# GNN kernel: setup spread over the first node stage, x kept in SBUF, transposes one step ahead

## Chip, cores, metric

One core of a Trainium2 chip. The metric is the time of the whole program on the device in microseconds (us), the median of the runs shown.

## What is computed

Two layers of a graph network on 6250 nodes of 160 channels (64 scalars, 32 vectors of three components) and 200000 edges, sorted by `dst`. Each layer normalises the nodes, projects them to messages' inputs (`lin`) and to a skip term (`skip`), weighs them per edge by a small network on the edge's features, sums them by node and adds a gated result to x. Cut to what matters here:

```python
h = relu(layernorm(x))                        # node stage, first half
s, v = h[:, :64] @ lin_s, h_v @ lin_v         # table of the edge stage
skip = h[:, :64] @ skip_s, h_v @ skip_v
w = act(edge_attr_64 @ fc1) @ fc2             # edge stage
agg = segment_sum(products(w, gathered(s, v), edge_vector))
pre = agg @ out + skip                        # pre-activation, summed in DRAM (acc)
x = x + concat(silu(pre_s), sigmoid(gate) * pre_v)   # next node stage, first half
```

The vector of an edge in layer 0 is `edge_attr_3` divided by its length (`rhat`).

## The kernel before

The program is a row of stages, each a block of its own for all engines with a barrier between: setup (`setup_phase`, L190), node stage 0 (`node_phase`, L478), edge stage 0, node stage 1, edge stage 1, node stage 2 (`build`, L1723).

**Setup.** It makes what later stages need. SP (L243 to L294) loads `dst`, four chunks of edge vectors, the node attribute `attr_c`, and then 78 small pieces of weights; it ends with four stores of `rhat`. VectorE (L336) reduces `dst` to the first and last node of each quarter of a group of edges (L342), TensorE transposes these (L331), VectorE reduces again (L350), and ACT sends the result through DRAM (`spans`, L314) back to all partitions (`ends_row`, L316). From that come the windows of the edge stages (L365 to L422). For each chunk, VectorE squares, sums, inverts and scales the edge vectors (L356 to L363), with ACT's square root between (L323). Last, VectorE scales the weights (L444 to L451).

**Node stages.** Ten steps of 640 nodes (128 partitions times 5 tiles of nodes; the last has 98 partitions). Stage 0 only projects, stage 1 combines and projects, stage 2 only combines. In a step VectorE sums the accumulators (`summed`, L586), gates (`gated`, L601), centres (`centred`, L617), sums the squares (`spread`, L629) and normalises (`normed`, L637); ACT takes the sigmoid (L677), the squares (L684), the square root (L691), copies the transposes out of PSUM (`turned`, L693) and the projections too (`copied`, L704). TensorE transposes seven blocks of a step (L748 to L750), waits for `turned`, and then projects each of the 5 tiles by two matmuls, A on all 128 rows (L759) and B on 32 rows (L760); both add into one bank of PSUM. Each matmul of 32-bit numbers is two instructions in the trace.

The order on every engine is written out by hand: VectorE's loop starts at L650, ACT's at L722, TensorE's at L738. SP (L513) loads x and the accumulators of a step two steps ahead into three buffers, stores the new x (L534) to DRAM in stages 1 and 2, and the projections (L541). In stages 1 and 2 x is loaded again from DRAM. GpSimd (POOL, L557) zeroes three of the four accumulators of layer 0 in 18 parts during node stage 0 (L178).

**Edge stages.** 200 groups of 1000 edges. Their first instructions read the table, the scaled weights and the windows; the first scatter of edge stage 0 waits for the zeroing.

## Time and profile before

| | us |
|---|---|
| median of 3 runs (5871.48 to 5880.36) | 5875.28 |
| profiled execution | 5872.49 |
| its span in the trace | 5870.6 |

The profile shows one execution by engine: PE (TensorE matmuls), PEld (its weight loads), DVE (VectorE), ACT, POOL (GpSimd), SP. Over the span PE is busy for 87%, DVE for 72%, POOL for 73%, ACT for 50%. A name like L759 is a line of the kernel. A line of a timeline gives start, duration, engine, line, operation, written and read tiles and the count; in square brackets stands how long the engine was idle before, and what released it. PEclk is the granted clock of TensorE, 1.00 for 2.4 GHz and 0.50 for 1.2 GHz. SPq, ACTq and POOLq are the queues that issue transfers.

### The profile page before, as it was taken

The page shows a single profiled execution, that of the slowest core. Times are in us where ns is not written, and L with a number is a line of the kernel's source. Part 1 is how long each engine was busy: PE and PEld are TensorE (multiplying, and loading weights), DVE is VectorE, ACT ScalarE, POOL GpSimd, SP SyncE. Part 2 cuts the span into 40 slices and gives each one's busy share as a digit, 9 for nine tenths or more (in the row PEclk, how much of TensorE's full clock was granted, in tenths as well). Part 3 has the DMA queues.
Part 4 walks back from the last instruction along what each step waited for, and adds up shares of the span by engine and source line. Part 5 has one row for each costly group of instructions (what it writes and reads, how often), then busy time and mean ns, then how long its engine had stood idle before and what let it go on. Part 6 is the DMA issues. An engine that isn't in the chain of part 4 may idle for free. (4 is left out here: it accounts for less than half of the span.)

```text
span 5870.6 us, 166023 instructions
## 1 busy us (share of the span) xinstructions
PE 5104.9 (87%) x54556; PEld 4208.3 (72%) x54556; DVE 4241.3 (72%) x9987; ACT 2921.7 (50%) x8715; POOL 4278.8 (73%) x3229
## 2 busy tenths in 40 slices
PE   2799999999999999999999994788888888888884
PEld 1488888888888888888888872466666666666663
DVE  5377777777777777777777765477676676776776
ACT  1277777777777777777777763222222222222221
POOL 0068888888888888888888881377777777777773
PEclk9599999999999999999999995699999999999997
DMA  5267676766766666666667667344444444444445
GB/s 186 78 130 129 118 118 117 120 119 120 119 118 117 117 118 118 117 118 118 120 120 119 119 97 221 93 102 101 100 103 100 100 102 100 101 102 100 101 101 164
DMA packets 669452, 683.37 MB, mean 116 GB/s; under 512 B 216418, under 2 KB 599946, under 8 KB 669394
## 3 DMA queue, kind: packets, MB, share of 16 engines
q0 software_dynamic: 309856, 303.73, 34.8%
q1 hardware_dynamic: 359284, 378.14, 22.3%
q10 hardware_dynamic: 254, 0.83, 0.0%
q8 instruction: 24, 0.39, 0.0%
q14 instruction: 34, 0.28, 0.0%
HBM read 457.05 MB, written 225.31 MB: 116 GB/s over the span
## 5 line engine op out<-in xcount | busy, mean ns | idle before, releaser
L1093 POOL DMA_INDIRECT acc<-e_outs,e_slot x1600 | 2736.4, 1710 | 709.0 <-issue 273.7
L1128 POOL DMA_INDIRECT e_xg<-table,e_idx x1600 | 1531.1, 957 | 704.8 <-issue 512.8
L1150 PE MATMUL psum<-fc,e_hid 64*125 64x224 f32 x3200 | 820.1, 377 | 78.0 <-ACT e_hid L1375 71.7
L1225 PE MATMUL psum<-e_mapped,e_same 125*125 125x194 f32 x3200 | 739.9, 353 | 11.5 <-ACT e_outs L1428 5.8
L1415 ACT ACTIVATE e_mapped<-psum 125x448 f32<-125x448 f32 x800 | 434.7, 543 | 545.8 <-PE psum L1213 545.8
L1150 PEld LDWEIGHTS psum<-fc,e_hid 64*125 64x125 f32 x3200 | 529.4, 184 | 226.0 <-issue 219.5
L1491 ACT ACTIVATE e_agg_sb<-psum 128x480 f32<-128x480 f32 x200 | 114.1, 570 | 1131.7 <-PE psum L1316 1113.4
L1225 PEld LDWEIGHTS psum<-e_mapped,e_same 125*125 125x125 f32 x3200 | 498.9, 186 | 239.7 <-issue 193.3
L1671 DVE TENSOR_TENSOR e_msg<-e_xg,psum 125x1024 f32<-125x1024 f32 x200 | 244.2, 1221 | 587.7 <-DMA e_xg<-table,e_idx 302.8
L1156 PE MATMUL psum<-e_xw,e_hot 64*125 64x160 f32 x3200 | 649.3, 323 | 0.0
L1199 PE MATMUL psum<-ident,e_msg 125*128 125x125 f32 (+1 forms) x4800 | 646.5, 270 | 0.0
L1299 PE MATMUL psum<-fc,e_hid 64*125 64x256 f32 x3200 | 443.6, 420 | 219.6 <-DVE e_msg L1680 219.6
L1554 DVE TENSOR_TENSOR e_msg<-e_wts,e_xg 125x256 f32<-125x256 f32 x400 | 168.4, 421 | 641.1 <-ACT e_xg L1399 641.1
L1199 PEld LDWEIGHTS psum<-ident,e_msg 125*128 125x128 f32 (+1 forms) x4800 | 548.3, 143 | 104.4 <-issue 104.4
L1408 ACT ACTIVATE e_turned<-psum 128x250 f32<-128x250 f32 x1600 | 617.8, 386 | 0.0
L1210 PE MATMUL psum<-out_s,e_turned 96*125 96x96 f32 x3200 | 613.7, 273 | 1.5 <-ACT e_turned L1408 1.5
L1213 PE MATMUL psum<-map_yz,e_turned 128*125 128x64 f32 x3200 | 612.3, 273 | 0.0
L1211 PE MATMUL psum<-map_q,e_turned 128*125 128x64 f32 x3200 | 569.7, 260 | 0.0
L1393 ACT ACTIVATE e_wts<-psum 125x448 f32<-125x448 f32 x800 | 434.6, 543 | 239.0 <-PE psum L1150 238.1
L1316 PE MATMUL psum<-e_msg,e_same 125*32 125x64 f32 (+2 forms) x22400 | 550.4, 255 | 1.2 <-DVE e_msg L1680 1.2
L1316 PEld LDWEIGHTS psum<-e_msg,e_same 125*32 125x32 f32 x22400 | 490.9, 111 | 79.6 <-issue 66.0
L1299 PEld LDWEIGHTS psum<-fc,e_hid 64*125 64x125 f32 x3200 | 350.3, 202 | 258.7 <-issue 244.4
(167 smaller groups left out, 10278.4 us busy)
## 6 DMA issues: line engine op xcount, KB each, us to landing
e_ef<-in_ef SPq DMA_DIRECT2D x400, 250.0 KB
e_keyrow<-in_src_row SPq DMA_DIRECT2D x200, 500.0 KB
e_row_of<-in_dst_row SPq DMA_DIRECT2D x400, 125.0 KB
nodes_acc<-acc SPq DMA_DIRECT2D x54, 480.0 KB, 6.8
acc<-e_outs,e_slot POOLq DMA_INDIRECT x1600, 3.8
e_xg<-table,e_idx POOLq DMA_INDIRECT x1600
acc<-e_win_outs SPq DMA_DIRECT2D x200, 96.0 KB
e_xw<-table SPq DMA_DIRECT2D x400, 40.0 KB
```

Source lines behind the costliest of these rows:

```text
L1093: pool.indirect_dma_start(k.acc[layer][j % ACCS], bass.IndirectOffsetOnAxis(ap=slot[b][:, j:j + 1], axis=0), outs[b][:, j, :], None, compu ...
L1128: pool.indirect_dma_start(xg[b][:, j, :], None, k.table[layer], bass.IndirectOffsetOnAxis(ap=idx_in[b][:, j:j + 1], axis=0)).then_inc(gath ...
L1150: return nc.tensor.matmul(w_ps[q % 2][0:P, j * WCOLS:(j + 1) * WCOLS], hid[b][half:half + 64, cols:cols + P], fc2[half:half + 64, 0:WCOLS] ...
L1156: return nc.tensor.matmul(x_ps[0:P, m * CH:(m + 1) * CH], hot[b][half:half + NEAR, cols:cols + P], xw[b][half:half + NEAR, :], start=True, ...
L1199: ins = nc.tensor.transpose(turned_ps[j][0:size, c * P:(c + 1) * P], msg[b][:, 2 * q + j, lo:lo + size], k.ident[0:P, 0:P])
L1210: nc.tensor.matmul(to[:, 0:96], turned[j][0:96, 0, :], out_s[:, :], start=True, stop=True)
L1211: nc.tensor.matmul(to[:, 96:160], turned[j][:, 1, :], k.map_q[layer][:, :], start=True, stop=True)
L1213: ins = nc.tensor.matmul(to[:, 160:224], turned[j][:, 2, :], k.map_yz[layer][:, :], start=True, stop=True)
L1225: ins = nc.tensor.matmul(sums_ps[0:P, j * SUMS:(j + 1) * SUMS], same[b][:, 2 * q + j, :], row, start=True, stop=True)
L1299: ins = nc.tensor.matmul(all_w_ps[0:P, col:col + SIGNED], hid[b][rows, t * P:(t + 1) * P], fc2[rows, :], start=True, stop=True)
L1316: ins = nc.tensor.matmul(agg_ps[QUARTER * q:QUARTER * (q + 1), to:to + cols], hots[b][:, 2 * q + t, comp, :], msg[b][:, 2 * q + t, of:of + ...
L1408: nc.scalar.activation(turned[j][:, 1:3, :].rearrange("c m e -> c (m e)"), turned_ps[j][:, P:3 * P], ACT.Copy).then_inc(turned_ready, 1)
```

## The change

The setup block is gone. Its work is a class `Setup` whose pieces are called within the loops of node stage 0. SP loads `dst`, the first x, the 14 pieces of layer 0's projection weights and the chunks of edge vectors; POOL issues the other weights, `spans`, `ends_row` and `attr_c`, and only then the zeroing, one part for each step. VectorE runs the memsets and the reductions of `dst` first, the second reductions in step 0, then in odd steps the sums and a quarter of the window arithmetic, in even steps the scaling of a chunk. ACT takes over the squares and the scaling of the weights (35 instructions in steps 6 to 9, after a wait for all weights).

x gets a tile for all ten steps (`x_all`) that lives through the program: node stages 1 and 2 don't load it, stage 1 doesn't store it, and the new x is written in place. TensorE issues the transposes of step n before the projections of step n-1; these come as four A and then four B, and then the fifth pair. ACT's square root of step n moves from the next round into the same one. In the edge stage some tiles now share the space of others (`mapped`), and an unused one is dropped; its instructions stay the same.

```diff
     k.quarter = sb("quarter", [128, GROUPS, 4])
     k.narrow = sb("narrow", [128, 1], INT32)
+    k.x_all = sb("x_all", [128, STEP_COUNT, NB, CH])
...
-    k.x1 = nc.dram_tensor("x1", [P, NT * CH], FP32).ap()
...
+    def sync_first(self, sp):
+
+        sp.dma_start(self.dst[:, :, :].rearrange("p g j -> p (g j)"), self.dst_col).then_inc(self.dst_in, 16)
+
+    def sync_maps(self, sp):
+
+        sp.wait_ge(self.cleared, 1)
+        for to, of in self.maps_of(0):
+            sp.dma_start(to, of).then_inc(self.maps_in, 16)
+
+    def sync_chunk(self, sp, c):
+
+        sp.dma_start(self.ea[:, c, :], self.ea3[:, self.chunk(c)]).then_inc(self.ea_in[c], 16)
+
+    def sync_rhat(self, sp, c):
+
+        sp.wait_ge(self.unit, c + 1)
+        sp.dma_start(self.k.rhat[:, self.chunk(c)], self.ea[:, c, :]).then_inc(self.stored, 16)
+
+    def sync_last(self, sp):
+
+        sp.wait_ge(self.stored, 16 * CHUNKS)
+
...
+    def gpsimd_first(self, pool):
+
...
+        pool.wait_ge(self.cleared, 2)
+        for l in (0, 1):
...
                     (k.map_q[l][64:128, 32:64], w[l]["out_v"][64:128, :]),
                     (k.map_yz[l][0:64, 0:32], w[l]["out_v"][64:128, :]),
-                    (k.map_yz[l][64:128, 32:64], w[l]["out_v"][64:128, :]),
...
+                pool.dma_start(to, of).then_inc(self.weights, 16)
+                n += 1
...
+            if l == 0:
+                pool.wait_ge(self.ends_out, 8)
+                pool.dma_start(k.spans, self.ends[:, :]).then_inc(self.spans, 16)
+                pool.wait_ge(self.spans, 16)
+                pool.dma_start(self.ends_row[:, :, :].rearrange("p g e -> p (g e)"),
+                               k.spans.rearrange("(o g) e -> o (g e)", o=1).to_broadcast([128, 8 * GROUPS])
+                               ).then_inc(self.spans, 16)
+        for part, lo, hi, col, name, row in WHOLE:
...
+                       by_node[0:whole].rearrange("(n p t) -> p n t", p=128, t=NB)).then_inc(self.weights, 16)
+        pool.dma_start(k.attr_c[0:lanes_of(STEP_COUNT - 1), NT - NB:NT],
+                       by_node[whole:NODES].rearrange("(p t) -> p t", t=NB)).then_inc(self.weights, 16)
+        self.n_weights = n + 2
...
+    def tensor_first(self, pe):
+
+        nc, k, PART = self.nc, self.k, self.PART
+        pe.wait_ge(self.mask, 5)
+        pe.wait_ge(self.ends_ready, 8)
+        for c in range(8):
+            for part in (0, 1):
+                ins = nc.tensor.transpose(k.banks[c][0:PART, part * P:(part + 1) * P],
+                                          self.ends_p[:, c, part * PART:(part + 1) * PART], k.ident[0:P, 0:P])
+            ins.then_inc(self.ends_psum, 1)
+        pe.wait_ge(self.ends_out, 8)
+        pe.wait_ge(self.maps_in, 16 * 14)
+
...
+    def scalar_squares(self, act, c):
+
+        act.wait_ge(self.ea_in[c], 16)
+        if c:
...
+    def scalar_norm(self, act, c):
+
+        act.wait_ge(self.summed, c + 1)
+        if c:
+            act.wait_ge(self.unit, c)
+        self.nc.scalar.activation(self.nrm[:, :], self.ss[:, :], ACT.Sqrt).then_inc(self.norm, 1)
...
+    def scalar_weights(self, act, part, parts):
+
+        if part == 0:
+            act.wait_ge(self.weights, 16 * self.n_weights)
+        for weights, factor in self.scaled_weights()[part::parts]:
+            self.nc.scalar.activation(weights, weights, ACT.Copy, scale=factor)
...
+    def vector_first(self, dve):
+
+        nc, k, PART = self.nc, self.k, self.PART
+        nc.vector.memset(k.maps_a[0][:, :], 0.0)
+        nc.vector.memset(k.maps_b[0][:, :], 0.0).then_inc(self.cleared, 1)
...
+        nc.vector.memset(k.whole[:, :, :], 0.0)
+        nc.vector.memset(k.zero[:, :], 0.0).then_inc(self.cleared, 1)
+        dve.wait_ge(self.dst_in, 16)
+        quarters_of = self.dst[:, :, :].rearrange("p g (h j) -> p (g h) j", h=4)
+        for c in range(8):
+            lo = 2 * PART * (c % 4)
+            nc.vector.tensor_reduce(self.ends_p[:, c, :], quarters_of[:, lo:lo + 2 * PART, :], AX.X,
+                                    ALU.min if c < 4 else ALU.max).then_inc(self.ends_ready, 1)
...
+    def vector_ends(self, dve):
...
+    def vector_sums(self, dve, c):
+
...
+    def vector_step(self, dve, n):
+
+        if n % 2 and n // 2 < CHUNKS:
+            self.vector_sums(dve, n // 2)
+            self.vector_windows(dve, n // 2)
+        if n % 2 == 0 and 0 < n // 2 <= CHUNKS:
+            self.vector_units(dve, n // 2 - 1)
...
-        x = some("x", [128, NB, CH], LOADS)
+        x = [k.x_all[:, n, :, :] for n in range(STEP_COUNT)]
+        setup = None if edges is None else Setup(nc, ctx, k, *edges)
...
             acc = some("acc", [128, ACCS, NB, OUT], LOADS)
-            gate, y, x1 = some("gate", [128, NB, 96]), sb("y", [128, NB, CH]), some("sum", [128, NB, CH])
+            gate, y = some("gate", [128, NB, 96]), sb("y", [128, NB, CH])
...
                 def load(n):
                     b, p = n % LOADS, lanes_of(n)
-                    sp.dma_start(x[b][0:p, :, :].rearrange("p t c -> p (t c)"),
-                                 step_rows(x_in, n)).then_inc(s.loaded[b].semaphore, 16)
+                    if not combine:
+                        sp.dma_start(x[n][0:p, :, :].rearrange("p t c -> p (t c)"),
+                                     step_rows(x_in, n)).then_inc(s.loaded[b].semaphore, 16)
                     for a in range(copies):
                         sp.dma_start(acc[b][0:p, a, :, :].rearrange("p t c -> p (t c)"),
                                      step_rows(k.acc[last][a], n)).then_inc(s.loaded[b].semaphore, 16)
 
-                def store_x1(n):
+                def store_out(n):
                     p = lanes_of(n)
                     s.x1_ready.reached(sp, n + 1)
-                    sp.dma_start(step_rows(x_out, n), x1[n % 2][0:p, :, :].rearrange("p t c -> p (t c)")
-                                 ).then_inc(s.x1_stored[n % 2].semaphore, 16)
+                    sp.dma_start(step_rows(x_out, n), x[n][0:p, :, :].rearrange("p t c -> p (t c)")
+                                 ).then_inc(s.x1_stored.semaphore, 16)
...
+                if setup:
+                    setup.sync_first(sp)
...
+                            if setup and m == 0:
+                                setup.sync_maps(sp)
+                                setup.sync_chunk(sp, 0)
...
-                    if combine and 0 <= n - 1 < STEP_COUNT:
-                        store_x1(n - 1)
+                    if setup and 0 < n < CHUNKS:
+                        setup.sync_chunk(sp, n)
+                    if x_out is not None and 0 <= n - 1 < STEP_COUNT:
+                        store_out(n - 1)
                     if project and 0 <= n - 3 < STEP_COUNT:
                         store_maps(n - 3)
-                for b in (0, 1):
-                    steps = len(range(b, STEP_COUNT, 2))
-                    if combine:
...
+                    if setup and n in range(4, 2 * CHUNKS + 4, 2):
+                        setup.sync_rhat(sp, n // 2 - 2)
...
+                setup.gpsimd_first(pool)
                 zero_past_nodes(pool, k, 0)
-                for copy in range(1, ACCS):
-                    for m in range(ZERO_PARTS):
-                        zero_part(pool, k, 0, copy, m)
+                for part in range((ACCS - 1) * ZERO_PARTS):
+                    if part < STEP_COUNT:
+                        s.normed.reached(pool, part + 1)
+                    zero_part(pool, k, 0, 1 + part // ZERO_PARTS, part % ZERO_PARTS)
...
-                    if n > 1:
-                        s.x1_stored[n % 2].reached(dve, 16 * (n // 2))
-                    tt(x1[n % 2][0:p, :, :], x[b][0:p, :, :], y[0:p, :, :], ALU.add).then_inc(s.x1_ready.semaphore, 1)
+                    tt(x[n][0:p, :, :], x[n][0:p, :, :], y[0:p, :, :], ALU.add).then_inc(s.x1_ready.semaphore, 1)
...
+                    setup.vector_first(dve)
...
+                    if setup and n == 0:
+                        setup.vector_ends(dve)
                     if project and n:
                         normed(n - 1)
                     if project and n < STEP_COUNT:
                         spread(n)
+                    if setup:
+                        setup.vector_step(dve, n)
...
-                if project and 0 <= n - 1 < STEP_COUNT:
-                    root(n - 1)
...
                     if n < STEP_COUNT:
                         squares(n)
+                        root(n)
+                    if setup and n % 2 and n // 2 < CHUNKS:
+                        setup.scalar_norm(act, n // 2)
                     if 0 <= n - 1 < STEP_COUNT:
                         turned(n - 1)
+                    if setup and n % 2 == 0 and n // 2 < CHUNKS:
+                        setup.scalar_squares(act, n // 2)
                     if 0 <= n - 2 < STEP_COUNT:
                         copied(n - 2)
+                    if setup and 0 <= n - 6 < 4:
+                        setup.scalar_weights(act, n - 6, 4)
...
-                for n in range(STEP_COUNT):
+                def transposes(n):
+
                     b, p = n % 2, lanes_of(n)
...
+
+                def projected(n):
+
+                    b, p = n % 2, lanes_of(n)
                     s.turned.reached(pe, n + 1)
-                    for t in range(NB):
-                        m = n * NB + t
-                        bank = k.banks[2 + m % 6]
-                        rows = slice(V_CH * (t % 4), V_CH * (t % 4 + 1))
-                        if m >= 6:
-                            s.copied.reached(pe, m - 5)
-                        nc.tensor.matmul(bank[0:p, 0:MAPS], hT_a[b][:, t, 0:p], maps_a[:, :], start=True, stop=False)
-                        nc.tensor.matmul(bank[0:p, 0:MAPS].rearrange("p (h c) -> p h c", c=V_CH)[:, 4:11:6, :],
-                                         hT_b[b][rows, t // 4, 0:p],
-                                         maps_b[rows, :].rearrange("r (h c) -> r h c", c=V_CH), start=False,
-                                         stop=True).then_inc(s.mapped.semaphore, 1)
+                    for tiles in (range(0, 4), range(4, NB)):
+                        for t in tiles:
+                            m = n * NB + t
+                            if m >= 6:
+                                s.copied.reached(pe, m - 5)
+                            nc.tensor.matmul(k.banks[2 + m % 6][0:p, 0:MAPS], hT_a[b][:, t, 0:p], maps_a[:, :],
+                                             start=True, stop=False)
+                        for t in tiles:
+                            rows = slice(V_CH * (t % 4), V_CH * (t % 4 + 1))
+                            to = k.banks[2 + (n * NB + t) % 6][0:p, 0:MAPS].rearrange("p (h c) -> p h c", c=V_CH)
+                            nc.tensor.matmul(to[:, 4:11:6, :], hT_b[b][rows, t // 4, 0:p],
+                                             maps_b[rows, :].rearrange("r (h c) -> r h c", c=V_CH), start=False,
+                                             stop=True).then_inc(s.mapped.semaphore, 1)
+
+                if setup:
+                    setup.tensor_first(pe)
+                for n in range(STEP_COUNT + 1):
+                    if n < STEP_COUNT:
+                        transposes(n)
+                    if n:
+                        projected(n - 1)
...
-        mapped = two("mapped", [P, G, ROW])
+        mapped_in = two("mapped", [128, G, ROW])
+        mapped = [x[0:P, :, :] for x in mapped_in]
...
-        agg_sb = two("agg_sb", [128, MSG])
-        winT = two("winT", [128, 4, WINDOW])
-        win_outs = two("win_outs", [WINDOW, OUT])
-        moved_in = two("moved_in", [WINDOW, WINDOW])
-        lift_in = two("lift_in", [WINDOW, WINDOW])
+        spare = [x[:, :, :].rearrange("p g c -> p (g c)") for x in mapped_in]
+        agg_sb = [x[:, 0:MSG] for x in spare]
+        winT = [x[:, MSG:MSG + 4 * WINDOW].rearrange("c (m e) -> c m e", m=4) for x in spare]
+        moved_in = [x[:, 1024:1024 + WINDOW] for x in spare]
+        lift_in = [x[:, 1024 + WINDOW:1024 + 2 * WINDOW] for x in spare]
+        win_outs = [x[:, 1024 + 2 * WINDOW:1024 + 2 * WINDOW + OUT] for x in spare]
...
-        setup_phase(nc, k, w, t["ea3"], t["attr"], t["dst_col"])
-        node_phase(nc, k, 0, t["x"], None)
+        node_phase(nc, k, 0, t["x"], None, (w, t["ea3"], t["attr"], t["dst_col"]))
 
         edge_phase(nc, k, 0, t["ef"], t["dst_col"], t["dst_row"], t["src_col"], t["src_row"], k.rhat)
-        node_phase(nc, k, 1, t["x"], k.x1)
+        node_phase(nc, k, 1, None, None)
         edge_phase(nc, k, 1, t["ef"], t["src_col"], t["src_row"], t["dst_col"], t["dst_row"], t["e1"], t["e0"])
-        node_phase(nc, k, 2, k.x1, out)
+        node_phase(nc, k, 2, None, out)
 
```

## Rows read from the trace of the kernel before

**Rows 1.** Busy us by stage (PE, PEld, DVE, ACT, POOL; PEclk, DMA share, GB/s): setup, node stages

```profile
0.00:95.30 95.30, 3.55 (x16) 3.14 (x16) 56.85 (x116) 3.43 (x5) 1.11 (x10) 1.00 0.24 76
...
106.30:242.60 136.30, 117.30 (x270) 59.89 (x270) 37.19 (x69) 35.28 (x107) 0.00 (x0) 0.58 0.50 180
...
3558.00:3732.00 174.00, 119.08 (x270) 60.73 (x270) 98.06 (x134) 75.53 (x189) 0.00 (x0) 0.51 0.61 207
...
5804.00:5870.60 66.60, 0.00 (x0) 0.00 (x0) 42.77 (x50) 7.31 (x11) 0.00 (x0) 0.50 0.77 265
```

**Rows 2.** Timeline from the start: us, duration, engine, line, operation, tiles, idle before

```profile
9.39 3.90 DVE L342 TENSOR_REDUCE ends_p<-dst 125x200 f32<-125x400 int32 x8 [6.83 <-DMA dst<-in_dst_col]
...
15.49 2.62 DVE L350 TENSOR_REDUCE ends<-psum 100x2 f32<-100x250 f32 x8
...
18.15 0.58 ACTq L314 DMA_DIRECT2D spans<-ends  x1
...
24.43 0.36 ACTq L316 DMA_DIRECT2D ends_row<-spans  x1
...
53.06 0.14 DVE L365 CAST trash<-trash_i 128x1 f32<-128x1 int32 x1
...
57.43 0.83 DVE L385 COPY quarter<-ends_row 128x800 f32<-128x800 f32 x1
...
109.27 1.54 PE L759 MATMUL psum<-maps_a,nodes_hT_a 128*128 128x352 f32 x2 [1.15 <-ACT nodes_hT_b L701]
```

**Rows 3.** SP's issues of the setup, and POOL's issues in 96 to 106 us

```profile
2.91 9.74 SPq L250 DMA_DIRECT2D attr_c<-in_attr  x1
...
24.73 0.59 SPq L275 DMA_DIRECT2D maps_a<-in_L_gnn_W_nl  x1
...
L178 POOL DMA_DIRECT2D acc<-zero x18 | 9.5, 534 | 0.0
```

**Rows 4.** Timeline of TensorE, one step of node stage 0, and its last matmuls

```profile
209.52 1.33 PE L748 MATMUL psum<-ident,nodes_h_a 128*128 128x128 f32 x5
...
212.43 1.54 PE L759 MATMUL psum<-maps_a,nodes_hT_a 128*128 128x352 f32 x2 [1.15 <-ACT nodes_hT_b L701]
...
213.90 0.69 PE L760 MATMUL psum<-maps_b,nodes_hT_b 32*128 32x64 f32 x2
...
214.51 1.54 PE L759 MATMUL psum<-maps_a,nodes_hT_a 128*128 128x352 f32 x2
...
234.42 0.59 PE L760 MATMUL psum<-maps_b,nodes_hT_b 32*98 32x64 f32 x2
```

**Rows 5.** Timeline of TensorE, first matmuls of edge stage 0

```profile
256.18 0.73 PE L1150 MATMUL psum<-fc,e_hid 64*125 64x224 f32 x1 [0.68 <-ACT e_hid L1375]
...
256.19 0.89 PE L1156 MATMUL psum<-e_xw,e_hot 64*125 64x160 f32 x2
```

**Rows 6.** Timeline of TensorE and busy time near 187 us, node stage 0

```profile
187.50 0.86 PE L759 MATMUL psum<-maps_a,nodes_hT_a 128*128 128x352 f32 x2 [1.15 <-ACT nodes_hT_b L701]
...
188.65 0.86 PE L759 MATMUL psum<-maps_a,nodes_hT_a 128*128 128x352 f32 x2
...
180.00:190.00 10.00, 8.85 (x26) 4.92 (x26) 1.15 (x3) 3.62 (x11) 0.00 (x0) 0.67 0.01 2
```

**Rows 7.** ACT's groups by line in node stage 1, 3595 to 3680 us

```profile
L677 ACT ACT_TABLE_LOAD x7 | 9.0, 1283 | 0.1
...
L684 ACT ACTIVATE nodes_square<-nodes_cent 128x800 f32<-128x800 f32 x6 | 5.1, 856 | 2.3 <-DVE nodes_cent L627 2.3
...
L677 ACT ACTIVATE nodes_gate<-nodes_acc 128x480 f32<-128x480 f32 x6 | 3.6, 603 | 0.1
```

**Rows 8.** Chain that ended last, node stage 2; then the landing times of one tile

```profile
5820.18 6.06 DMA nodes_acc<-acc
...
5831.48 6.05 DMA nodes_acc<-acc
...
DMA to landing us min/median/max: 4.3/6.8/13.1
```

More of the change, by code:

```diff
@@ new lines, in sem @@
+            return ctx.enter_context(nc.semaphore(f"setup_{name}"))
+        self.EC = EC = GROUPS * G // CHUNKS
+        self.PART = PART = GROUPS // 2
+        self.ea = sb("ea", [P, CHUNKS, EC * 3])
+        self.sq = sb("sq", [P, EC * 3])
+        self.ss, self.nrm, self.inv = (sb(name, [P, EC]) for name in ("ss", "nrm", "inv"))
+        self.dst = sb("dst", [P, GROUPS, G], INT32)
+        self.ends_p = sb("ends_p", [P, 8, 2 * PART])
+        self.ends = sb("ends", [PART, 16])
+        self.ends_row = sb("ends_row", [128, PART, 16])
@@ new lines, in __init__, with chunk, maps_of @@
+        self.dve_step, self.unit, self.stored = sem("dve_step"), sem("unit"), sem("rhat_stored")
+        self.filled, self.mask, self.dst_in = sem("filled"), sem("masks"), sem("dst_in")
+        self.ends_ready, self.ends_psum, self.ends_out = sem("ends_p"), sem("ends_psum"), sem("ends")
+        self.spans, self.last = sem("spans"), sem("last")
+        self.n_maps, self.n_weights = 12, 0
+    def chunk(self, c):
+        return slice(c * self.EC * 3, (c + 1) * self.EC * 3)
+    def maps_of(self, l):
+        a, b, w, t0 = self.k.maps_a[l], self.k.maps_b[l], self.w[l], CH + 96
+        return ((a[0:64, 0:64], w["lin_s"]), (a[0:64, CH:t0], w["skip_s"]),
+                (a[64:96, 64:96], w["lin_v"]), (a[96:128, 96:128], w["lin_v"]),
+                (a[64:96, t0:t0 + 32], w["skip_v"]), (a[96:128, t0 + 32:t0 + 64], w["skip_v"])) + tuple(
+                    part for r in range(0, 128, 32)
+                    for part in ((b[r:r + 32, 0:32], w["lin_v"]), (b[r:r + 32, 32:64], w["skip_v"])))
@@ L284, in _ @@
-            for part, lo, hi, col, name, row in WHOLE:
-                cols = 96 if name == "out_s" else V_CH
-                sp.dma_start(k.whole[lo:hi, part, col:col + cols],
-                             w[1][name][row:row + hi - lo, :]).then_inc(s_weights, 16)
-                n += 1
-            for c in range(CHUNKS):
-                sp.wait_ge(s_unit, c + 1)
-                sp.dma_start(k.rhat[:, c * EC * 3:(c + 1) * EC * 3], ea[:, c, :]).then_inc(s_stored, 16)
-            sp.wait_ge(s_stored, 16 * CHUNKS)
@@ new lines, in gpsimd_first @@
+                    (k.map_yz[l][64:128, 32:64], w[l]["out_v"][64:128, :])):
+                pool.dma_start(to, of).then_inc(self.weights, 16)
+                n += 1
+            for half in (0, 64):
+                for to, of, size in ((W_SS, 0, 64), (W_SV, 64, 64), (W_VV, 128, 32),
+                                     (W_DOT, 160, 32), (W_CROSS, 192, 32)) + (((W_MINUS, 192, 32),) if l else ()):
+                    pool.dma_start(fc2[half:half + 64, to:to + size],
+                                   w[l]["fc2"][:, of:of + size]).then_inc(self.weights, 16)
+                    n += 1
@@ new lines, in gpsimd_first @@
+            if l == 0:
[6 more added lines that the diff above has]
+        for part, lo, hi, col, name, row in WHOLE:
+            cols = 96 if name == "out_s" else V_CH
+            pool.dma_start(k.whole[lo:hi, part, col:col + cols],
+                           w[1][name][row:row + hi - lo, :]).then_inc(self.weights, 16)
+            n += 1
@@ L372, in _ @@
+            nc.vector.tensor_copy(self.iota_p[:, :], self.iota_pi[:, :]).then_inc(self.last, 1)
+            dve.wait_ge(self.spans, 32)
+            dve.wait_ge(self.last, 1)
+            of_quarter = self.ends_row[:, :, :].rearrange("p (g h) e -> p e g h", h=4)
             first, final = of_quarter[:, 0:8, :, :], of_quarter[:, 8:16, :, :]
```

361 lines of the change are left out of this document (137 added, 224 removed).

## The prediction

> **What bounds the kernel now.** I read the busy time by stage first, then the timeline of the setup and of each node stage, then the waits inside one step. The program runs in order: setup, node stage 0, edge stage 0, node stage 1, edge stage 1, node stage 2. The change edits the setup and the three node stages only; the code of the two edge stages stays, so the 5387 us from 242.6 to 3558 and from 3732 to 5804 are taken as unchanged. What is left to win from lies in about 480 us [rows 1].
>
> The setup is a chain of its own: no node work starts before 95.3 us, TensorE is busy for 3.55 us of that and the DMA share is 0.24 [rows 1]. In it the reader should see two queues that wait for issue, not for data: two `attr_c` transfers hold SP from 2.91 to 24.73, and 78 weight transfers follow [rows 3]. The first projection runs at 109.27 [rows 2].
>
> In node stage 0 TensorE sets the pace, at the lower clock. One step is five tiles of A (1.47 us, L759) and B (0.61 us, L760), so 10.4 us, then the transposes (1.76 us from 209.52 to the idle time before 212.43), then 1.15 us of idle time in which ACT copies the transposes out of PSUM: 13.3 us [rows 4]. The granted clock of the stage is 0.58, so mostly the 1.2 GHz level [rows 1]. In node stage 1 the same TensorE step holds, but VectorE is close behind with 98.06 us for ten steps, 9.8 a step [rows 1]. Node stage 2 has no TensorE work; its chain goes from a finished step to the next load, to its landing (6.06 us), to the sums, with 11.30 us for two steps [rows 8].
>
> **Start of stage 0.** After the change no stage border stands between setup and node work. The order on VectorE decides: `dst` lands and its eight reductions end at 13.3 [rows 2], as now. The first centring (x is loaded right behind `dst`) and the second reductions end near 18.1, as now [rows 2]. The round trip of `spans` through DRAM takes 6.28 us (18.15 to 24.43) [rows 2], now on POOL's queue, which by then has issued 18 weight transfers; at 0.534 us each [rows 3] those take 9.6 us, begun right behind the memsets of the first microseconds, so POOL is free by 18. Then `ends_row` must land, and VectorE waits for it inside step 1, with `normed(1)` queued behind it. The trace doesn't show when it landed; bounds are 4.3 us (the quickest landing of an accumulator load [rows 8]) and 9.4 us (`dst`, of like size, from the program's start [rows 2]). I take 6, nearer the lower end, since `ends_row` goes to 128 partitions as the accumulators do. So 30.5, plus 4.7 for the first part of the window arithmetic (53.06 to 58.26 [rows 2], less 0.5 for four small instructions that run before the wait), 3.5 for centring and norm of the next step (VectorE's own 4.5 us a step, from 37.19 over some eight steps [rows 1], less the spread), and 1.76 for transposes: the first projection starts at 41 us instead of 109.27, with 39 to 46 as bounds. TensorE transposes step 1 before it projects step 0, so this wait falls fully on the first projection.
>
> **Steps of stage 0.** The 1.15 us idle time goes, because the projection of step n-1 stands between a transpose and its use. B is now issued for four tiles in a row, on four different groups of 32 rows. Bounds for these four: 2.44 us as now (4 x 0.61 [rows 4]) and 0.61 us (all at once). Edge stage 0 shows two matmuls on different halves of the rows starting 0.01 us apart [rows 5], so I take 0.85, near the lower end. A projection is then 5 x 1.47 + 0.85 + 0.61 = 8.8 us, and a step 10.6 us on TensorE. Into these steps go VectorE's setup work (56.85 us in all [rows 1], less than 6 us a step beside about 4.5 of its own) and on ACT the squares and 35 scalings. They fit under 10.6 us, but not everywhere: `root(n)` now stands ahead of `turned(n-1)` on ACT and waits for VectorE, so here and there `normed` is a little late. Ten projections and eight transposes make 102 us; I add 2 for that. The last projection ends at 41 + 104 = 145 instead of 235.0 [rows 4]; copies, stores and the stage's end behind it (to 242.6) stay. Stage 0 and setup: -90 us, of which 68 is the earlier start and 22 the shorter steps.
>
> Costed at nothing in this part: POOL's 66 weight transfers. 64 x 0.534 with the wait for `spans`, plus `attr_c`, put them between 51 and 71 us (`attr_c` costs between 1 and 22 us, its time on SP [rows 3]); ACT needs them in its step 6, at about 94 us. The cover is some 20 us; past it each us is one on the end. Zeroing of the accumulators moves behind them on POOL, one part a step; the last eight go out near 121 us and are first needed in the edge stage. The four `rhat` stores sit in SP's queue behind map stores whose data are ready later than `unit`, so they hold nobody up; the 22 us that they cost at the end of the setup now lie beside node work.
>
> **Node stage 1.** TensorE's step would be 10.6 here too, but a second chain is longer. From the end of a projection two steps back: last copy on ACT (0.5, estimate), table load and gate (1.28 + 0.60), squares (0.86) [rows 7], then one VectorE round (9.8 [rows 1]), transposes 1.76 and projection 8.8. That is 23.6 us for two steps, 11.8 a step, with semaphores 12. Against 13.3 this gives 9 x 1.3 = 12; the first projection starts later, since it now waits for the norm of step 1 (one VectorE round, 9.8, less the 2.9 of transposes and idle time that were ahead and about 1 for the missing x load), so 6 comes back: -6, with bounds 0 and -14.
>
> **Node stage 2.** A step moves 0.96 MB of accumulators instead of 1.36 with x. For two steps: one issue less (0.4) and a shorter landing, between 4.3 us (the quickest [rows 8], and also 6.06 by volume) and 6.06; I take 4.9, nearer the quick end because the volume says so too. So 1.5 for two steps, 7 for nine, and 1 at the first load: -8, bounds -3 and -13 (VectorE's 42.77 us [rows 1] become the bound).
>
> **Sum.** -90 - 6 - 8 = -104 on a span of 5870.6, which was 5872.5 as a run: 5768.5. The median of the runs shown is 5875.3, 2.8 above the profiled run, so I set 5771. A measurement of this kernel tells about 0.2% (12 us) from no change.
>
> **Rivals.**
> 1. *B doesn't overlap.* Each pair keeps its 0.61. A projection is 10.4, a step 12.2: +15 in stage 0, and half of 1.6 for each of nine steps, +7, in stage 1: 5793. For it: the two instructions of a pair share one row group, and today A and B never overlap [rows 4]. Against it: [rows 5].
> 2. *The setup is not hidden.* `ends_row` lands late, or VectorE's setup pieces make `normed` late in most odd steps: a first projection at 50 and steps of 12 make +9 and +13: 5793. For it: VectorE is in order and `normed(n)` stands behind every piece. Against: 101 us of its work (57 of setup, some 44 of its own) in 145.
> 3. *The clock rises.* Now and then TensorE is granted 2.4 GHz in these stages: at 187.50 a pair A takes 0.86 and tiles are 1.15 apart, in a stretch with a clock of 0.67, and it falls back within 2 us [rows 6]. With the idle time gone it might hold. VectorE would then pace: about 9 a step in stage 0 (-15) and 9.8 in stage 1 (-19): 5737. Against it: before it fell back TensorE was busy without a gap too.
> 4. *POOL starves: slower.* The place is ACT's wait for all weights in step 6. Every weight transfer now goes through POOL while VectorE works; with c us each, they are in at about 36 + 64 c (36 is memsets, the `spans` trip and `attr_c` at its upper bound), and stage 0 ends some 60 later. Stage 0 ends no earlier than now at c = 2.3, and the whole is slower by 12 us at c = 2.7. The row says 0.534, issued while VectorE ran its node step [rows 3]; at five times that (2.67) the kernel comes out about 9 us slower, at six times (3.2) by 43, so 5918. The Trainium skill, SBUF — State Buffer, section "SBUF: two separate sides", holds that DMAs issued from GpSimd starve for descriptors while VectorE runs a two-port mode, and section "A bandwidth-pool intuition that's wrong (but worth ruling out)" gives about 620 ns alone against 3100 ns beside a copy. By that figure, an estimate, c would be near 3 and this rival would hold. The trace speaks against it only for the VectorE instructions that ran there; memsets and plain copies are few in the new stage.
>
> **How the numbers follow.** Forecast 0.54 (own range 5752 to 5790, from the bounds above), rival 1 0.14, rival 2 0.14, rival 3 0.13, rival 4 0.05. The range 5740 to 5806 leaves out rival 4, most of rival 3 and the joint case of 1 and 2. All but rival 4 are faster by far more than 12 us, so faster is 0.95; rival 4 is split into slower 0.04 and, where c lies between 2.5 and 2.7, same 0.01.
>
> **What would show it.** Right: a first L759 successor near 41 us, A tiles 1.47 apart without a gap of 1.15, edge stage 0 beginning near 153, ACT never waiting for the weight transfers, node stage 1 with 12 us a step, node stage 2 near 58 us. Wrong: POOL transfers above 1 us each, VectorE waiting long for `ends_row`, B pairs still 0.61 apart in the groups of four, or edge stages that differ by more than a few us in length.

## The result and the profile after

The changed kernel takes 5730.28 us (median of 4 runs, 5728.89 to 5735.2) against 5877.78 of the kernel before beside it: a ratio of 0.9752, 95% interval 0.9735 to 0.9769. Forecast were 5771 us and a range of 5740 to 5806. The direction was right, the gain of 147 us is larger than the 104 forecast, and the time lies outside the range. The profiled execution took 5731.62 us, its span is 5729.8.

The first fence is the busy time by stage of the changed kernel, cut where SP issues the first transfer of each stage, and two stretches of 10 us at the end of node stage 0 (columns as in [rows 1]; the third number is the length).

```profile
0.00:147.02 147.02, 61.48 (x286) 39.59 (x286) 87.73 (x157) 56.22 (x155) 47.23 (x97) 0.87 0.72 240
147.02:3463.53 3316.51, 3175.74 (x24400) 2689.40 (x24400) 2573.93 (x6806) 2370.36 (x7400) 2737.84 (x1600) 0.99 0.69 117
3463.53:3597.97 134.44, 60.22 (x270) 38.30 (x270) 98.32 (x135) 76.49 (x189) 0.00 (x0) 0.73 0.61 209
3597.97:5669.30 2071.33, 1691.28 (x29600) 1393.96 (x29600) 1428.13 (x2800) 428.76 (x1001) 1529.47 (x1600) 0.97 0.40 100
5669.30:5729.80 60.50, 0.00 (x0) 0.00 (x0) 42.78 (x50) 6.63 (x11) 0.00 (x0) 0.50 0.72 225
...
110.00:120.00 10.00, 10.00 (x59) 5.56 (x57) 0.00 (x0) 6.58 (x22) 3.79 (x8) 1.00 1.00 389
120.00:130.00 10.00, 0.63 (x4) 0.24 (x2) 0.00 (x0) 0.00 (x0) 0.00 (x0) 0.62 1.03 404
```

The same cuts of the kernel before give this table (us):

| stage | before | after | change | forecast |
|---|---|---|---|---|
| setup and node stage 0 | 242.6 | 147.0 | -95.6 | -90 |
| edge stage 0 | 3316.1 | 3316.5 | +0.4 | 0 |
| node stage 1 | 174.1 | 134.4 | -39.7 | -6 |
| edge stage 1 | 2072.3 | 2071.3 | -1.0 | 0 |
| node stage 2 | 65.5 | 60.5 | -5.0 | -8 |

The miss is node stage 1. TensorE is busy there for 60.22 us instead of 119.08 [rows 1] with the same 270 instructions, at a granted clock of 0.73 instead of 0.51. The timeline of TensorE in the changed kernel shows how (A is L833, B is L838, transposes begin with L819):

```profile
44.38 4.01 PE L833 MATMUL psum<-maps_a,nodes_hT_a 128*128 128x352 f32 x8
...
52.67 2.53 PE L833 MATMUL psum<-maps_a,nodes_hT_a 128*128 128x352 f32 x8
...
95.57 1.33 PE L819 MATMUL psum<-ident,nodes_h_a 128*128 128x128 f32 x5 [4.18 <-DVE nodes_h_b L706]
...
97.12 3.25 PE L833 MATMUL psum<-maps_a,nodes_hT_a 128*128 128x352 f32 x8
100.29 0.45 PE L838 MATMUL psum<-maps_b,nodes_hT_b 32*128 32x64 f32 x8
100.67 0.86 PE L833 MATMUL psum<-maps_a,nodes_hT_a 128*128 128x352 f32 x2
101.46 0.43 PE L838 MATMUL psum<-maps_b,nodes_hT_b 32*128 32x64 f32 x2
...
120.25 0.38 PE L838 MATMUL psum<-maps_b,nodes_hT_b 32*98 32x64 f32 x2
...
3495.42 1.33 PE L819 MATMUL psum<-ident,nodes_h_a 128*128 128x128 f32 x5 [68.20 <-DVE nodes_h_b L706]
...
3505.22 1.33 PE L819 MATMUL psum<-ident,nodes_h_a 128*128 128x128 f32 x5 [8.04 <-DVE nodes_h_b L706]
...
3566.99 1.33 PE L819 MATMUL psum<-ident,nodes_h_a 128*128 128x128 f32 x5 [4.06 <-DVE nodes_h_b L706]
...
3578.73 0.64 PE L819 MATMUL psum<-ident,nodes_h_a 98*128 98x98 f32 x5
```

Most steps begin at the 1.2 GHz level (five transposes in 1.33 us, as in [rows 4]) and end at the 2.4 GHz level: four A take 3.25 us, or 4.01, where at 1.47 us each they would take 5.9; the fifth takes 0.86, as in [rows 6]. Of the first six steps of stage 0 every second one stays at the upper level throughout (four A in 2.53 us). In the kernel before a step ran 10.4 us without a gap and stayed at the lower level [rows 4]. TensorE is now ahead and waits for VectorE (`nodes_h_b`) in nearly every step, 2 to 4 us in stage 0 and mostly 3.4 to 4.3 in stage 1. In node stage 1 the nine pitches from the first transposes (3495.42) to the last (3578.73) take 83.3 us, 9.26 a step on average, against 13.34 before; most are 9.8 to 10.8, and the last two are 6.9 and 4.8.

The timeline of the other engines in stage 0 of the changed kernel:

```profile
24.22 0.56 POOL L304 DMA_DIRECT2D setup_ends_row<-spans  x1 [4.53 <-DMA spans<-setup_ends]
...
34.77 0.15 DVE L443 TENSOR_SCALAR setup_iota_m<-setup_iota_p 64x1 f32<-64x1 f32 x1 [8.01 <-DMA setup_ends_row<-spans]
...
42.59 3.95 POOL L309 DMA_DIRECT2D whole<-in_L_gnn_lin_wv  x7
...
49.03 1.05 POOL L316 DMA_DIRECT2D attr_c<-in_attr  x1
...
93.90 0.54 SPq L590 DMA_DIRECT2D table<-nodes_maps  x1
...
109.07 4.71 POOL L178 DMA_DIRECT2D acc<-zero  x9 [2.71 <-DVE nodes_h_b L706]
...
119.30 7.92 SPq L590 DMA_DIRECT2D table<-nodes_maps  x1
...
132.78 1.88 ACT L784 ACTIVATE nodes_maps<-psum 98x352 f32<-98x352 f32 x5 [15.18 <-DMA acc<-nodes_maps]
```

Two things are to be seen. VectorE stands still for 8.01 us until `ends_row` is there, 10.5 us after its issue. And the stage has a tail that nobody forecast: the last projection ends at 120.6, but ACT waits 15.18 us for an earlier store to free a tile of `maps`, while the DMA engines move 389 and 404 GB/s; nine parts of zeroing had gone out at 109.07. The stage ends at 147.

### The profile page after: what moved, and what is told of

It reads as the page before. It is cut to its first block and busy times, and to the rows that moved or that the text cites. A ratio compares the mean times of both kernels' runs of the same rounds, so it can differ in the third digit from the quotient of the medians.

```text
span 5729.8 us, 165972 instructions
## 1 busy us (share of the span) xinstructions
PE 4988.7 (87%) x54556; PEld 4161.2 (73%) x54556; DVE 4230.9 (74%) x9948; ACT 2938.5 (51%) x8755; POOL 4314.5 (75%) x3297
## 5 line engine op out<-in xcount | busy, mean ns | idle before, releaser
L1575 ACT ACTIVATE e_mapped<-psum 128x480 f32<-128x480 f32 x200 | 114.2, 571 | 1130.2 <-PE psum L1400 1082.7
L1309 PEld LDWEIGHTS psum<-e_mapped,e_same 125*125 125x125 f32 x3200 | 498.9, 186 | 242.6 <-issue 192.9
```

What stands on the lines that cost most here:

```text
L1309: ins = nc.tensor.matmul(sums_ps[0:P, j * SUMS:(j + 1) * SUMS], same[b][:, 2 * q + j, :], row, start=True, stop=True)
```

## The experiments

Open were: what lifted the clock (the order of A and B, or the idle time that the transposes ahead took away), what each edit to TensorE's order is worth, what holds the tail of stage 0, and what the kept x brings.

### What lifts the clock

**g_only**, the kernel before with the grouped order alone:

```diff
-for t in range(NB): A(t); B(t)
+for tiles in (range(0, 4), range(4, NB)):
+    for t in tiles: A(t)
+    for t in tiles: B(t)
```

> The kernel before with one edit: each step issues four A, four B, then the fifth A and B. Theory 1 (the order A,B,A,B holds TensorE at the 1.2 GHz level, four A in a row lift it): the granted clock of node stages 0 and 1 rises from 0.61 and 0.51 to about 0.7, a step falls from 13.3 to 8.5-10 us, the whole to about 5805 us. Theory 2 (the 1.15 us idle time between transposes and projections holds it down): the clock stays at 0.61 and 0.51, a step falls only by the 1.6 us by which four B overlap, to 11.8, the whole to about 5847 us.

Measured: 5803.27 us, ratio 0.9858 (0.984 to 0.9876). Busy time of node stages 0 and 1 and the timeline of two steps:

```profile
95.30:196.80 101.50, 56.76 (x270) 33.00 (x270) 43.72 (x80) 36.98 (x110) 10.18 (x19) 0.80 0.76 276
3511.84:3643.00 131.16, 66.57 (x270) 38.13 (x270) 96.09 (x130) 74.47 (x188) 0.00 (x0) 0.71 0.80 274
```

```profile
108.45 4.10 PE L758 MATMUL psum<-maps_a,nodes_hT_a 128*128 128x352 f32 x8 [1.15 <-ACT nodes_hT_b L701]
...
116.15 2.63 PE L758 MATMUL psum<-maps_a,nodes_hT_a 128*128 128x352 f32 x8 [1.15 <-ACT nodes_hT_b L701]
118.71 0.45 PE L763 MATMUL psum<-maps_b,nodes_hT_b 32*128 32x64 f32 x8
```

Theory 1 holds to 2 us. The idle time of 1.15 us is still in every step, and the clock rises. In stage 0 the pitch falls to 6.2 us, below the 8.5 to 10 expected (116.15 to the next step's first A at 122.38), until ACT has to wait 15.56 us for a store, ahead of 144.12, with DMA shares of 1.02 and 1.01 around it (110 to 130 and 130 to 150 us). Node stage 1 takes 135.9 us (3511.84 to 3647.77): this edit alone takes 38.2 us off it, where the whole change takes 39.7.

**b_full** asks whether it is the alternation or B's 32 rows. A and B alternate as before, but the B of the first four tiles of a step covers all 128 rows, against weights with zeros in the 96 others; the fifth B stays on 32:

```diff
-rows = slice(V_CH * (t % 4), V_CH * (t % 4 + 1))
+rows = slice(0, 128) if t < 4 else slice(0, V_CH)
-maps_b[rows, :]
+wide[rows, t % 4, :]
```

> The kernel before, A and B alternating, but each B of the first four tiles runs on all 128 rows, against weights that are zero outside the tile's 32 rows (same columns, same sums; four small copies and a memset at the start of each stage build them). If it is the 32 rows of B that hold the clock down, it rises as in the grouped order: a step of 9.5 to 10.5 us, the whole about 5815 us. If it is the alternation itself, the clock stays at 0.61 and 0.51 and the whole at 5878 us, give or take 10.

Measured: 5801.02 us, ratio 0.9855 (0.9838 to 0.9871), the same as g_only. Node stages 0 and 1, and the timeline:

```profile
95.30:198.11 102.81, 59.89 (x270) 40.27 (x270) 44.66 (x85) 37.18 (x110) 10.19 (x19) 0.89 0.75 273
3515.91:3648.32 132.41, 65.71 (x270) 44.17 (x270) 98.79 (x140) 75.63 (x189) 0.00 (x0) 0.73 0.80 272
```

```profile
110.71 1.49 PE L768 MATMUL psum<-maps_a,nodes_hT_a 128*128 128x352 f32 x2
111.99 0.53 PE L769 MATMUL psum<-nodes_wide,nodes_hT_b 128*128 128x64 f32 x2
112.31 1.49 PE L768 MATMUL psum<-maps_a,nodes_hT_a 128*128 128x352 f32 x2
...
118.83 0.81 PE L768 MATMUL psum<-maps_a,nodes_hT_a 128*128 128x352 f32 x2
119.47 0.33 PE L769 MATMUL psum<-nodes_wide,nodes_hT_b 128*128 128x64 f32 x2
119.64 0.81 PE L768 MATMUL psum<-maps_a,nodes_hT_a 128*128 128x352 f32 x2
```

So it isn't the alternation by itself: with more work for TensorE (zeros) the clock rises. And a pair is shorter at either level: 1.60 us (110.71 to 112.31) at 1.2 GHz against 2.08 [rows 4], and 0.81 at 2.4 GHz against 1.15 [rows 6]. A itself takes 1.28 us until its B starts (110.71 to 111.99), not 1.47. So a change between 128 and 32 rows costs time in which the records count TensorE as busy. Whether the lower level came from the 32 rows themselves or from this hidden time isn't told apart.

**g_off**, the changed kernel with A and B alternating again (the edit of g_only backwards):

> The changed kernel with A and B alternating again; transposes still run a step ahead. Theory 1 (order of A and B): granted clock of node stage 1 back near 0.5, TensorE's step 12.2 us, node stage 1 longer by about 20 us, stage 0 by 20 to 30, the whole about 5780 us. Theory 2 (idle time): the clock stays near 0.73 in node stage 1 and the whole lies within 10 us of 5730.

Measured: 5775.78 us, ratio 0.9806 (0.9789 to 0.9822), as theory 1 has it. Node stage 1 takes 152.8 us (+18.4), stage 0 15.7 more than the changed kernel, a little under the 20 to 30 expected:

```profile
0.00:162.72 162.72, 108.11 (x286) 58.77 (x286) 87.44 (x157) 58.72 (x155) 46.83 (x97) 0.63 0.65 217
...
3481.47:3634.23 152.76, 91.02 (x270) 49.88 (x270) 98.14 (x135) 79.36 (x189) 0.00 (x0) 0.62 0.53 184
```

The clock is not all the way back to 0.51, as theory 1 had it: in some steps it does reach the 2.4 GHz level. So theory 2 holds in part, as gt_off below shows. But the missing gap alone is not enough: from 42.57 to 67.75 us this kernel's TensorE works without idle time, and the clock stays at the lower level (granted 0.50 from 43 to 67 us).

**t_off**, the changed kernel with the transposes directly ahead of their own projections:

```diff
-for n in range(STEP_COUNT + 1):
-    if n < STEP_COUNT: transposes(n)
-    if n: projected(n - 1)
+for n in range(STEP_COUNT):
+    transposes(n)
+    projected(n)
```

> The changed kernel with the transposes of a step directly ahead of its own projections again; A and B stay grouped. Theory 1 (order of A and B): the clock still rises in each step, VectorE still sets the pace, the whole within 12 us of 5730. Theory 2 (idle time): granted clock of node stage 1 back near 0.5, a step of 11.8 us, the whole about 5770 us.

Measured: 5735.14 us, ratio 0.9745 (0.9728 to 0.9761), the same as the changed kernel. In node stage 1 the idle time of 1.15 to 1.30 us is back in the steps, and the clock is still up:

```profile
3461.70:3590.79 129.09, 62.37 (x270) 36.29 (x270) 97.67 (x135) 75.42 (x189) 0.00 (x0) 0.72 0.63 217
```

The stage is 5.3 us shorter than in the changed kernel (129.1 against 134.4): its first projection no longer waits for the transposes of step 1 and starts 34.1 us after the stage's start instead of 43.2. So where VectorE sets the pace, running ahead costs time in this stage; the time of the whole doesn't show it.

**gt_off**, both edits to TensorE's order undone, shows what the transposes ahead are worth at the lower clock:

> The changed kernel without both edits to TensorE's order: A and B alternate, and the transposes stand directly ahead of their own projections. The clock stays near the 1.2 GHz level as in the kernel before, and with TensorE setting the pace the 1.15 us idle time counts again: a step of 13.3 us in both stages instead of the 12 of the kernel that only alternates, so node stage 1 near 170 us, and the whole 15 to 25 us above that kernel's 5776, at 5796. If the idle time costs nothing even then, the whole lies within 6 us of 5776.

Measured: 5797.3 us, ratio 0.9852 (0.9835 to 0.9868). The step is 13.34 us again (69.16 to 82.50), and node stage 1 takes 171.8 us:

```profile
69.16 1.33 PE L819 MATMUL psum<-ident,nodes_h_a 128*128 128x128 f32 x5
...
72.06 1.54 PE L834 MATMUL psum<-maps_a,nodes_hT_a 128*128 128x352 f32 x2 [1.15 <-ACT nodes_hT_b L766]
...
82.50 1.33 PE L819 MATMUL psum<-ident,nodes_h_a 128*128 128x128 f32 x5
```

```profile
3492.06:3663.81 171.75, 119.02 (x270) 60.60 (x270) 98.32 (x135) 75.74 (x189) 0.00 (x0) 0.51 0.48 163
```

Here the clock is all the way back, at 0.51, and TensorE is busy for 119.02 us as before the change, where g_off has 0.62 and 91.02. With A and B alternating, then, the transposes ahead save more than the idle time: in some steps they bring the clock up too. Whether that is due to the missing gap or to the A that now follows the transposes directly isn't told apart.

The four kernels make a table of ratios to the kernel before:

| | transposes ahead | not ahead |
|---|---|---|
| A and B alternate | 0.9806 | 0.9852 |
| grouped | 0.9752 | 0.9745 |

Running ahead is worth 0.0046 (some 27 us, give or take 14) where TensorE sets the pace, and nothing that the whole shows once it doesn't. The two edits don't add up: grouping is worth 0.0054 with the transposes ahead and 0.0107 without. What is left in gt_off is the merged setup with the moved square root, and the kept x: 0.0148, some 87 us. Its setup and stage 0 take 169.1 us, 73.5 less than before, with the old step.

### What holds the tail of stage 0

**zero_early** moves all zeroing right behind the issue of `ends_row` on POOL:

```diff
 pool.dma_start(self.ends_row ...)
+for part in range((ACCS - 1) * ZERO_PARTS): zero_part(pool, k, 0, ...)
...
-for part in range((ACCS - 1) * ZERO_PARTS):
-    if part < STEP_COUNT: s.normed.reached(pool, part + 1)
-    zero_part(pool, k, 0, ...)
```

> The changed kernel with all zeroing of the accumulators issued by POOL right behind the load of ends_row (about 25 us) instead of behind the weights and one part for each step. Theory 3 (the last 27 us of stage 0, after the last projection, wait for DMA: nine parts of zeroing are issued at 109 us and the stores queue behind them): stage 0 ends near 128 us instead of 147, the whole near 5712 us. Rival (the same bytes have to move, so stores, x and weights are late instead): within 6 us of 5730.

Measured: 5734.13 us, ratio 0.9749 (0.9732 to 0.9765): the rival. The wait has only moved: the time from the last projection to the end of the stage falls from 26 to 10 us (137.97 to 148.28), but the last projection ends 17 us later. From the busy time in pieces and ACT's timeline:

```profile
40.00:60.00 20.00, 12.63 (x54) 7.81 (x54) 18.62 (x32) 9.48 (x25) 20.00 (x39) 0.76 1.02 412
...
120.00:140.00 20.00, 15.93 (x74) 9.50 (x74) 4.27 (x9) 10.60 (x33) 0.00 (x0) 0.83 0.44 136
```

```profile
80.95 1.89 ACT L782 ACTIVATE nodes_maps<-psum 128x352 f32<-128x352 f32 x5 [15.98 <-DMA acc<-nodes_maps]
```

The DMA engines are full from 40 us on, the stores of the first steps come late, and ACT waits 15.98 us at 81 instead of 15.18 at 133; later the engines are half empty (0.44).

**win_late** lets the window arithmetic begin in step 3 instead of step 1:

```diff
-if n % 2 and n // 2 < CHUNKS:
-    self.vector_windows(dve, n // 2)
+if n % 2 and 0 < n // 2 <= CHUNKS:
+    self.vector_windows(dve, n // 2 - 1)
```

> The changed kernel with the four parts of the window arithmetic in steps 3, 5, 7, 9 instead of 1, 3, 5, 7, so that VectorE doesn't stand still for ends_row in step 1. VectorE's 8.0 us wait goes and the first projection starts near 36 us instead of 44.4. If VectorE's chain sets the end of stage 0, the whole falls by about 8 us, to 5722; if the DMA tail sets it (theory 3), stage 0 still ends at 145 to 149 and the whole lies within 3 us of 5730.

Measured: 5730.57 us, ratio 0.9741 (0.9724 to 0.9757), but the four runs are 5718.89, 5728.96, 5732.17 and 5733.11, and the profiled one is the first. In it the wait is gone, the first projection starts at 31.09, the stage ends at 138.2, and ACT still waits for a store:

```profile
121.95 1.88 ACT L785 ACTIVATE nodes_maps<-psum 98x352 f32<-98x352 f32 x5 [12.20 <-DMA acc<-nodes_maps]
```

Three of four runs show none of this gain, so the experiment fits the tail as the bound but does not prove it.

**both** puts the two together:

> Early zeroing and the later window arithmetic together. Theory 3: with the DMA tail gone VectorE's chain sets the end, so the second edit now counts: stage 0 ends near 120 us, the whole near 5704. Rival (same bytes): within 6 us of 5730.

Measured: 5731.87 us, ratio 0.9744 (0.9728 to 0.976). ACT's wait for a store grows, since an earlier start meets the zeroing's burst earlier:

```profile
73.32 1.89 ACT L783 ACTIVATE nodes_maps<-psum 128x352 f32<-128x352 f32 x5 [19.98 <-DMA acc<-nodes_maps]
```

Theory 3 in its first form has fallen.

**spread** issues eight of the 18 parts among the weights (one after every five), where the DMA share of the changed kernel was low (0.47 from 25 to 50 us), and the other ten one in each step:

> The changed kernel with the zeroing spread: eight of its 18 parts are issued among the weight transfers (25 to 50 us, one after every five weights), the other ten one in each step. Theory 3, narrowed (what hurts is a burst of zeroing, wherever it stands; the transfers of the stage fit otherwise): no wait of ACT for a store above 5 us, stage 0 ends near 131 us instead of 147, the whole near 5714, a ratio of about 0.972. Rival (the bytes themselves fill the DMA engines from 50 us on): stage 0 ends at 143 to 149, a ratio within 0.001 of 0.9752.

Measured: 5723.06 us, ratio 0.9728 (0.9715 to 0.9742). Its five runs (5722.07 to 5726.41) all lie below the four of the changed kernel, though the intervals of the ratios overlap. The stage and ACT's longest wait for a store:

```profile
0.00:136.18 136.18, 66.09 (x286) 41.48 (x286) 87.30 (x157) 56.23 (x155) 47.40 (x97) 0.86 0.76 259
```

```profile
70.23 1.89 ACT L795 ACTIVATE nodes_maps<-psum 128x352 f32<-128x352 f32 x5 [6.01 <-DMA acc<-nodes_maps]
```

The burst is part of it: the wait falls from 15.18 to 6.01 us and the stage from 147.0 to 136.2, not to the 131 expected. What holds the rest is not shown. It is the fastest version of this study by its median.

**spread_late**, spread and win_late together:

> The spread zeroing together with the later window arithmetic. Theory 3, narrowed: VectorE's chain starts 8 us earlier and sets the end: stage 0 ends near 123 us, the whole near 5706, a ratio of about 0.971. Rival (bytes): a ratio within 0.001 of 0.9752.

Measured: 5727.75 us, ratio 0.9738 (0.9725 to 0.9751), no better than spread. The stage ends at 137.7, and ACT's longest wait for a store is 11.72 us:

```profile
79.37 1.89 ACT L796 ACTIVATE nodes_maps<-psum 128x352 f32<-128x352 f32 x5 [11.72 <-DMA acc<-nodes_maps]
```

Again the earlier start runs into full DMA engines (share 1.02 from 40 to 60 us).

### What the kept x brings

**x_back** puts x's traffic back into stages 1 and 2: a load for each step into tiles that nothing reads, counted in the semaphores that the sums wait for, and the store of stage 1.

```diff
 def load(n):
+    if combine: sp.dma_start(again[b], step_rows(x_again, n)).then_inc(s.loaded[b], 16)
     for a in range(copies): ...
-s.loaded[b].reached(dve, 16 * copies * (n // LOADS + 1))
+s.loaded[b].reached(dve, 16 * (copies + 1) * (n // LOADS + 1))
```

> The changed kernel with x's traffic put back: in node stages 1 and 2 every step also loads 640 rows of x from DRAM (into tiles that nothing reads, and the sums wait for them as before), and stage 1 stores its new x to DRAM. If the kept x is what shortened node stage 2, it takes 66 us again instead of 60.5 (+6); node stage 1 gains at most 2 us, since VectorE paces it. The whole 5736 to 5740. If x's traffic was hidden anyway, both stages keep their lengths within 2 us and the whole stays at 5730.

Measured: 5750.71 us, ratio 0.978 (0.9767 to 0.9793). Node stages 1 and 2:

```profile
3466.85:3603.48 136.63, 60.80 (x270) 38.39 (x270) 98.20 (x135) 76.51 (x189) 0.00 (x0) 0.72 0.77 264
...
5681.30:5748.20 66.90, 0.00 (x0) 0.00 (x0) 42.78 (x50) 6.64 (x11) 0.00 (x0) 0.50 0.77 263
```

Node stage 2 is 6.4 us longer, as expected. Node stage 1 is 2.2 us longer, but the kernels above whose code of this stage is that of the changed kernel spread from 134.3 to 136.4 us there, so these 2.2 us are not clear of chance. The whole lost more than these 9 and more than the 10 expected at most: of the 18.4 us between the two spans 6.5 lie in edge stage 1, whose code is the same in both. Between all kernels of this study that stage takes 2066 to 2083 us, so this part stays open.

## Why the prediction was wrong

**The step that failed** is the term for TensorE: "A projection is then 5 x 1.47 + 0.85 + 0.61 = 8.8 us", with the durations of the lower clock. It paced stage 0 at 10.6 us and, by way of the chain over two steps, node stage 1 at 12. Measured are a clock that rises within most steps and a pace set by VectorE, 9.26 us on average in stage 1. Nor was 1.47 the price of A at the lower clock: it holds the cost of the change to and from 32 rows, without which A takes 1.28 (b_full). A clock that rises was rival 3, at a chance of 0.13 and a price of 5737. Its mechanism, the idle time that goes, is the smaller part: it lifts the clock of node stage 1 from 0.51 to 0.62 while A and B alternate (gt_off, g_off), and the row against it (TensorE busy without a gap before it fell back, [rows 6]) was right that a missing gap doesn't hold the clock up. The runs show the main cause in the other half of the same edit: g_only lifts the clock with the idle time left in, and t_off keeps it up. Four B in a row were priced as an overlap of 1.6 us a step; they were worth 38 us in stage 1.

The Trainium skill, TensorE: Matmul & The Clock Gate, section "Loop structure matters more than you think", says that the loop nest decides whether matmuls run at the full clock; its bad example is a long wait between matmuls. The loop nest did decide here, but the kernel before had no gap in 10.4 us [rows 4], and g_only has the same gaps at a higher clock: here gaps don't tell the two orders apart.

Point by point:
- **First projection** at 44.38 us, forecast 41 with bounds 39 to 46 (with the 9.4 us taken as the upper bound of `ends_row` its terms add up to 44). The sum was right but for `ends_row`: 10.5 us to land, above the upper bound of 9.4, and VectorE waited for it with everything queued behind, as forecast.
- **Ten projections** end 76 us later, forecast 104: the clock, and with it the pace of VectorE.
- **The end of stage 0**: "copies, stores and the stage's end behind it stay" gave 8 us; they take 26. The zeroing was costed at nothing because the edge stage alone needs it. But its transfers share the DMA engines with the stores, and the nine parts at the end meet the last ones. This error of 18 us and the one above nearly cancel, so that -90 came close to -95.6 by luck. For the earlier start by itself 68 us were forecast; gt_off, with the old step, gains 73.5 in setup and stage 0. That is near, but no clean test: without the transposes ahead its first projection starts at 27.64 already.
- **B overlaps**: eight instructions in 0.45 us where two take 0.43. Rival 1 is out. The Trainium skill, the same page, section "Part 3: Packing small matmuls — row/col tiling", has matmuls on different groups of 32 rows run at once; the trace agrees.
- **Setup not hidden** (rival 2): VectorE's waits after `ends_row` are 1.7 us and less; the first projection comes 3 us late, not 9, and the steps are shorter than forecast.
- **POOL's transfers** (rival 4): 3.95 us for seven weights issued while VectorE was busy, 0.56 each; the last of all is issued by 50, and ACT scales from 85.28 without a wait for them. The estimate of c near 3, drawn from the page SBUF — State Buffer of the Trainium skill, does not hold beside these instructions of VectorE; the measurement decides. `attr_c` costs POOL 1.55 and 1.05 us for its two parts, near the lower bound.
- **Node stage 1**: the first projection does come 6 us later (43.2 us after the stage's start, before 37.3), as forecast; the rest of the term was the clock. That keeping x helps there is not shown (x_back).
- **Node stage 2**: -5.0, forecast -8 with bounds -3 and -13; x_back gives 6.4 back. The median landing of an accumulator load, over both stages, fell from 6.8 us [rows 8] to 5.8, not to the 4.9 taken.
- **Edge stages**: unchanged, within 1 us in the profiled executions.

## What to carry to other kernels

A step of TensorE at the lower clock without a gap is not a fixed price: look at how many rows each matmul covers and in what order, and try the order by itself, before any duration at the lower level goes into a sum. When an edit makes the engine that sets the pace twice as fast, ask what the time that it no longer takes was covering: here the zeroing, whose transfers then stood in the way of the stores; moved as one block, they only moved the wait. An edit that hides idle time of an engine (the transposes ahead) is worth 27 us or nothing, depending on whether that engine still sets the pace; where it doesn't, the later first projection even cost 5 us in node stage 1 (t_off).

## What was unexpected of the hardware

- Between A on 128 rows, a B on 32 rows costs more than a B of the same columns on 128 rows: 2.08 against 1.60 us a pair at the 1.2 GHz level, 1.15 against 0.81 at 2.4 GHz. With the first TensorE stayed at 1.2 GHz for most of both stages (granted 0.51 in node stage 1), with the second it reached 2.4 GHz in each step (0.73).
- While zeroing fills the DMA engines, a single issue on SP lasts long: 7.92 us for one store of the changed kernel, against 0.54 for the same store of an earlier step at 93.90. The Trainium skill, DMA: Bandwidth & Descriptors, section "Issuing engines are not separate DMA queues", says that transfers of all engines share the same DMA engines; the trace agrees, and here it reached back into the issuing queue.
- The two parts of `attr_c` hold POOL for 1.55 and 1.05 us; on SP they held it for 9.74 us and some 12 more [rows 3].
